# The tail of a two-layer decoder, its two batches in step or one behind the other

### Which function is being tuned?

```python
# x: 2 batches x 512 tokens x 128; every stage works on the layer norm of x and adds to x
x = x + _L0_attn_ref(_layernorm(x), ...)
x = x + _L0_xattn_ref(_layernorm(x), ctx_1024, ctx_1024, mask, ...)
x = x + _L0_ffn_ref(_layernorm(x), ...)     # causal attention, then the first mixture: 8 experts, 256 wide, GELU
x = x + _L1_attn_ref(_layernorm(x))         # divergence attention
x = x + _L1_xattn_ref(_layernorm(x), ctx_1024, ...)
x = x + _L1_ffn_ref(_layernorm(x), ...)     # the second mixture: 8 experts, 512 wide, SiLU

def _L1_attn_ref(x):
    logp = jax.nn.log_softmax(x, axis=-1)
    p = jnp.exp(logp)
    neg_ent = jnp.sum(p * logp, axis=-1)
    cross = jnp.einsum('bid,bjd->bij', p, logp)
    attn = jax.nn.softmax(-(neg_ent[:, :, None] - cross), axis=-1)
    return jnp.einsum('bij,bjd->bid', attn, x)

def _L1_xattn_ref(q_in, k_v, Wq, bq, Wk, bk, Wv, bv):   # 154 context rows
    q = q_in @ Wq + bq; k = k_v @ Wk + bk; v = k_v @ Wv + bv
    attn = jax.nn.softmax(jnp.einsum('bid,bjd->bij', q, k) * SCALE, axis=-1)
    return jnp.einsum('bij,bjd->bid', attn, v)
```

### Which lines change?

The tail is no longer gone through stage by stage. Batch 0's divergence attention is put between the first mixture's experts of batch 1; batch 0's cross-attention and batch 1's divergence attention up to the transposed weights stand between the mixtures; batch 1's weighted sum and cross-attention stand among the second mixture's experts of batch 0. The divergence attention now has two banks for each batch instead of four more for its scores, and one set of row tiles for both batches in place of one for each; `down` runs two experts behind `hidden` in the last part of the first mixture. The 50 filler matmuls ahead of the divergence attention become 16, and others are placed anew. The diff, cut to TensorE's list, ScalarE's and VectorE's; the functions called are the loop bodies of before, taken apart by batch:

```diff
-        a_p, a_lp = ([wide[:, 4 * b + i, :]... for b in range(NB)] for i in range(2))
-        a_pT, a_lpT = ([wide[:, 4 * b + i, :] for b in range(NB)] for i in (2, 3))
+        a_p, a_lp = (qk_b[:, 0, i]... for i in range(2))
+        a_pT, a_lpT = (qk_b[:, 1, i]... for i in range(2))
+        pair = [(bank[0], bank[1]), (bank[6], bank[7])]
 # TensorE
+            def divergences(b, some):
+                S = lambda name: sem(f"d_{name}")
+                for t in some:
+                    if t == 0:
+                        pe.wait_ge(S("t_ready"), 2 * (b + 1))
+                    if t >= 2:
+                        pe.wait_ge(S("e_ready"), NT * b + t - 1)
+                    mm(pair[b][t % 2][:], a_pT[:, t * P:t * P + P], a_lpT, start=True, stop=True)\
+                        .then_inc(S("s_full"), 1)
+            def experts_0():
+                transpose_z(3, 0)
+                ...
+                for g in range(NB * E):
+                    hidden(3, g)
+                    ...
+                    if 1 <= g <= E:
+                        down(3, g - 1)
+                    ...
+                    if g == E + 5:
+                        turn_rows(0)
+                    if g == E + 6:
+                        divergences(0, (0, 1))
+                    if g == E + 7:
+                        turn_weights(0, (0, 1))
+                    if g >= E + 2:
+                        down(3, g - 2)
+                    if g == E + 6:
+                        divergences(0, (2, 3))
+                    if g == E + 7:
+                        turn_weights(0, (2, 3))
+                down(3, NB * E - 2)
+                weighted_rows(0)
+                down(3, NB * E - 1)
+            def between_experts():
+                keep_busy(16, bank[2])
+                turn_z(5, 0)
+                keep_busy(2, bank[2])
+                queries(0)
+                keep_busy(2, bank[2])
+                context_scores(0)
+                keep_busy(6, bank[2])
+                turn_context(0)
+                keep_busy(3, bank[2])
+                context_values(0)
+                turn_rows(1)
+                keep_busy(4, bank[2])
+                divergences(1, range(NT))
+                turn_weights(1, (0, 1))
+                turn_z(6, 0)
+                turn_weights(1, (2, 3))
+            def experts_1():
+                loaded(pe, "l1r")
                 router_input(0)
+                loaded(pe, "moe1")
                 for g in range(NB * E + 1):
+                    if g == E:
+                        pe.wait_ge(zT_ready, zt_index(6, 1) + 1)
                     if g < NB * E:
+                        hidden(6, g)
                     if g == 0:
+                        weighted_rows(1)
+                        logits(6, 0)
                     if g == 2:
+                        queries(1)
+                    if g == 4:
+                        context_values(1)
+                    if g == 6:
+                        turn_gates(0)
+                    if g == 7:
+                        second_bias(0)
                         router_input(1)
                     if g:
+                        down(6, g - 1)
                     if g == 1:
+                        pe.wait_ge(sem("m6_r_ready"), 1)
+                        turn_z(5, 1)
                     if g == 2:
+                        context_scores(1)
+                    if g == 3:
+                        turn_context(1)
+                    if g == 5:
+                        turn_z(6, 1)
+                    if g == E:
+                        logits(6, 1)
+                    ...
-                keep_busy(50, bank[2])
-                ...
 # ScalarE
+            def experts_0():
+                copy_zT(3, 0)
+                exp_logits(3, 0)
+                for g in range(NB * E):
+                    if g == E + 5:
+                        copy_rows(0)
+                    if g == E + 6:
+                        weights(0)
+                        copy_weights(0, (0, 1))
+                    if g == E + 7:
+                        copy_weights(0, (2, 3))
+                    hidden(3, g)
+                    ...
+                    if g == E + 3:
+                        use_log_exp()
+                        row_sums(0)
+                        row_exps(0)
+                use_log_exp()
+            def between_experts():
+                copy_zT(5, 0)
+                queries(0)
+                context_exps(0)
+                row_sums(1)
+                copy_context(0)
+                row_exps(1)
+                copy_rows(1)
+                weights(1)
+                copy_weights(1, (0, 1))
+                copy_zT(6, 0)
+                copy_weights(1, (2, 3))
+            # experts_1: queries(1), context_exps(1) ahead of hidden(6, 3); copy_context(1) ahead of hidden(6, 4)
 # VectorE
+            def experts_0():
+                ...
+                for g in range(NB * E):
+                    add_expert(3, g)
+                    ...
+                    if g == E - 1:
+                        ...
+                        next_input(4, 0)
+                        row_maxima(0)
+                    if g == E:
+                        row_logs(0)
+                    if g == E + 1:
+                        entropies(0)
+                    if g == E + 4:
+                        invert_sums(0, sem("d_e_ready"))
+                    if g == E + 6:
+                        add_normed(4, 0, sem("d_o_full"), pair[0][0])
+                        norm_begin(0, x, True)
+                dve.sem_inc(x_added, 1)
+                norm_end(0, x, z, True, done=z_ready)
+            def between_experts():
+                dve.wait_ge(x_added, added(3, 1))
+                next_input(4, 1)
+                context_maxima(0)
+                row_maxima(1)
+                invert_sums(0, sem("c_p_ready"))
+                row_logs(1)
+                add_normed(5, 0, sem("c_o_full"), bank[0])
+                norm_begin(0, x, True)
+                entropies(1)
+                norm_end(0, x, z, True, done=z_ready)
+                dve.wait_ge(z_ready, z_count(6, 0))
+                add_residual(6, 0)
+                invert_sums(1, sem("d_e_ready"))
+                add_normed(4, 1, sem("d_o_full"), pair[1][0])
+                norm_begin(1, x, True)
+                gate_logits(6, 0)
+                norm_end(1, x, z, True, done=z_ready)
+                gates(6, 0)
+            # experts_1: context_maxima(1) after expert 1, add_normed(5, 1) and next_input(6, 1) after expert 3
```

More of the change, by code:

```diff
@@ L642, in cross_attention @@
                 last.then_inc(S("proj_full"), 1)
-            def experts(s):
-                n, fc = (0, F0) if s == 3 else (1, F1)
-                S = lambda name: sem(f"m{s}_{name}")
[L649 to L667, removed]
-                    for c in range(fc):
[L669 to L710, removed]
@@ new lines, in router_input, with logits @@
+            def router_input(b):
+                S = lambda name: sem(f"m6_{name}")
+                pe.wait_ge(zT_ready, zt_index(6, b) + 1)
+                if b:
+                    pe.wait_ge(S("gT_ready"), b)
+                mm(bank[0][:], rw1[:], zT[:, b, :], start=True, stop=True).then_inc(S("r_full"), 1)
+            def logits(s, b):
+                S = lambda name: sem(f"m{s}_{name}")
+                if s == 6:
+                    pe.wait_ge(S("r_ready"), b + 1)
+                if s == 6 and b:
+                    pe.wait_ge(S("be2_added"), b)
+                if b:
+                    pe.wait_ge(S("gate_in"), b)
+                src, w = (zT[:, b, :], router) if s == 3 else (rT, rw2)
+                for t in range(NT):
+                    last = mm(bank[1][:, t * E:t * E + E], src[:, t * P:t * P + P], w[:],
+                              start=True, stop=True)
+                last.then_inc(S("logit_full"), 1)
@@ new lines, in hidden @@
+            def hidden(s, g):
+                n, fc = expert_sizes(s)
+                S = lambda name: sem(f"m{s}_{name}")
+                b, e = divmod(g, E)
+                for c in range(fc):
+                    m = g * fc + c
+                    if m >= 4:
+                        pe.wait_ge(S("h_ready"), m - 3)
+                    f = e * fc + c
+                    mm(bank[2 + m % 4][:], w1[n][:, f * P:f * P + P], zT[:, b, :],
+                       start=True, stop=True).then_inc(S("h_full"), 1)
@@ new lines, in down @@
+            def down(s, g):
+                n, fc = expert_sizes(s)
+                S = lambda name: sem(f"m{s}_{name}")
+                e = g % E
+                pe.wait_ge(S("h_ready"), (g + 1) * fc)
+                if s == 6 and g == 0:
+                    pe.wait_ge(x_added, added(4, 1))
+                if g >= 2:
+                    pe.wait_ge(S("e_done"), g - 1)
+                for t in range(NT):
+                    for c in range(fc):
```

(308 more changed lines are left out.)

277 lines of the change are left out of this document (37 added, 240 removed).

### What does the profiler show before the change?

One profiled execution on the slowest core, in us unless ns is written; L12 is line 12 of the kernel. 1 busy time (PEld: TensorE's weight loads), 2 busy tenths in 40 slices (PEclk: granted clock), 3 DMA queues, 4 the chain that ended last, 5 costly groups with the idle time before them and its releaser, 6 DMA issues. The chain is left out here.

```text
span 648.7 us, 12237 instructions
## 1 busy us (share of the span) xinstructions
PE 582.6 (90%) x4284; PEld 346.2 (53%) x4299; DVE 348.4 (54%) x1579; ACT 359.8 (55%) x861; POOL 113.9 (18%) x208
## 2 busy tenths in 40 slices
PE   8888987989989798897898898999998789999998
PEld 4534444434446344464444444677646547777677
DVE  6777775655652667448777574655434353312112
ACT  2767786747770587514778574543283454533441
POOL 3277000005550255400700001000000010000000
PEclk9998998999999999996989799999999989999999
DMA  7600000000000000025000000000000000000000
GB/s 218 202 1 2 2 2 1 3 0 2 2 1 1 2 1 1 2 70 190 2 2 3 1 2 1 1 2 1 1 2 0 1 2 0 2 1 17 0 1 18
DMA packets 9598, 12.29 MB, mean 19 GB/s; under 512 B 2361, under 2 KB 7105, under 8 KB 9281
## 3 DMA queue, kind: packets, MB, share of 16 engines
q1 hardware_dynamic: 9536, 11.50, 5.8%
HBM read 10.97 MB, written 0.52 MB: 18 GB/s over the span
## 5 line engine op out<-in xcount | busy, mean ns | idle before, releaser
L1481 DVE CUSTOM_DVE_ANT_0 rest<-bank,con 128x128 bf16<-128x128 f32 (+3 forms) x256 | 112.7, 488 | 50.5 <-PE bank L423 44.3
L952 ACT ACTIVATE pT<-bank 128x512 f32<-128x512 f32 (+1 forms) x192 | 91.3, 533 | 26.5 <-PE bank L441 26.2
L1659 DVE SCALAR_TENSOR_TENSOR x<-bank,gate,x 128x128 f32<-128x128 f32 x128 | 36.2, 345 | 107.1 <-PE bank L684 106.8
L1074 ACT ACTIVATE wide<-bank,cols 128x512 f32<-128x512 f32 x64 | 43.5, 687 | 50.9 <-PE bank L673 50.8
L684 PEld LDWEIGHTS bank<-values_x,wide 128*128 128x128 f32 x512 | 59.5, 192 | 7.2 <-issue 6.9
L423 PE MATMUL bank<-qkT 64*128 64x128 bf16 (+3 forms) x256 | 56.0, 318 | 7.7 <-DVE top L1481 4.2
L1016 ACT ACTIVATE pT<-pT,xneg 128x154 f32<-128x154 f32 x128 | 53.0, 416 | 17.7 <-DVE xneg L1538 14.6
L684 PE MATMUL bank<-values_x,wide 128*128 128x128 f32 x512 | 59.6, 275 | 0.0
L673 PE MATMUL bank<-zT,early 128*128 128x512 f32 x128 | 59.6, 609 | 0.0
L1258 POOL TENSOR_TENSOR ln_r<-ln_var,ln_pow 128x4 f32<-128x4 f32 x12 | 12.1, 1011 | 240.4 <-DVE ln_var L1303 240.4
L1538 DVE CUSTOM_DVE_ANT_0 pT<-bank,mask 128x154 f32<-128x154 f32 x128 | 35.1, 312 | 30.7 <-PE bank L576 30.3
(11 more groups left out here) (265 smaller groups left out, 980.4 us busy)
## 6 DMA issues: line engine op xcount, KB each, us to landing
early<-in_we SPq DMA_DIRECT2D x1, 2048.0 KB, 8.1
w_l<-in_w SPq DMA_DIRECT2D x1, 1024.0 KB, 6.6
x<-in_x SPq DMA_DIRECT2D x2, 256.0 KB, 3.6
early<-in_xWk SPq DMA_DIRECT2D x1, 512.0 KB, 6.3
early<-in_xWv SPq DMA_DIRECT2D x1, 512.0 KB, 7.3
early<-in_xWq SPq DMA_DIRECT2D x1, 512.0 KB, 8.1
early<-in_xWo SPq DMA_DIRECT2D x1, 512.0 KB, 7.1
con<-in_con SPq DMA_DIRECT2D x1, 384.0 KB, 4.3
```

Source lines behind the costliest of these rows:

```text
L952: af(pT[:, g % 3, hh, at:at + w], bank[4 + m % 3][:, 0:w], ACT.Exp)\
L1074: ins = af(hT[:, m % 8, :], bank[2 + m % 4][:], ACT.Silu, bias=be1[:, f:f + 1])
L1481: v.tensor_tensor_reduce(s_scr[:, i % 2, 0:w], bank[1 + n_item % 3][:, 0:w], causal[:, TOK - w:TOK], 1.0, LOWEST, ALU.add, ALU.max, top[:, ...
```

### How long did it take before?

| what | value |
|---|---|
| time, median of three runs | 649.61 us |
| the profiled execution: its own time / its span | 650.46 us / 648.7 us |
| TensorE matmul busy, share of the span | 582.6 us, 90% |
| TensorE weight load busy | 346.2 us, 53% |
| ScalarE busy | 359.8 us, 55% |
| VectorE busy | 348.4 us, 54% |
| GpSimd busy | 113.9 us, 18% |
| mean granted TensorE clock | 0.976 of full |

### What did the forecast say?

TensorE was taken to bound both mixtures, with 27.2 of the 61.1 us between them waiting. 26.5 + 10.5 + 9.7 against 61.1 gave 14.4 us less; minus 3 to 4 us, 11 us: 638.5 us, between 632.0 and 645.5.

### Did it help?

New time over old: 0.9724, so faster.

The changed kernel takes 633.33 us (median of four runs, 632.62 to 633.59) against 649.85 us before: 16.5 us less, ratio 0.9724 (95% interval 0.9679 to 0.9769). Applied to the 649.61 us that the forecast started from, that ratio is 631.7 us.

The account below looks back on a forecast made before the run.

Parts of the forecast that it names:

- The main cause: Between the mixtures: of 61.1 us on TensorE about 27.2 us are waiting; the change moves work under the mixtures, removing almost no matmul.
- The fillers: Between the mixtures: 17.8 us of TensorE's 51.73 busy us are filler matmuls, counted as waiting, leaving about 33.9 us useful.
- Work moved into the first mixture: First mixture: batch 0's divergence moves in and lengthens it by about 10.5 us.
- four busy times: Batch 0's divergence taken as half of 2.5 us of row transposes, 7.1, 4.4 and 7.4 us, about 10.5 us.
- The chain left between the mixtures: Between the mixtures: batch 0's norm through cross-attention, second norm and router, about 26.5 us, batch 1's divergence in its gaps.
- Work moved into the second mixture: Second mixture: batch 1's weighted sum and cross-attention move in and lengthen it by 9.7 us.
- The step that failed: 3 to 4 us off the gain for TensorE's waits at interleaving points (ScalarE table swaps) and lower clock after gaps.
- the sum of 14.4 us: Whole tail: 26.5 + 10.5 + 9.7 against 61.1 us between the mixtures, 14.4 us less before deductions.
- The way to the other side: Fixed-order filling stalls experts about 2 us per interleaving point, exposed chain grows to 35 us; nothing won, near 653 us.

### Why was the prediction right in its mechanism and too small in its size?

Forecast were 638.5 us (632.0 to 645.5), 11 us less than before; measured are 633.33 us, 16.5 us less. By the measured ratio of 0.9724, the 649.61 us that the forecast started from become 631.7 us, below its range.

**The main cause**, as forecast: TensorE's waiting between the two mixtures now lies under expert matmuls. Its filler and idle time there fell from 27.2 to 12.7 us, 14.5 of the 16.2 us that the tail won in the traces. Both halves of the move carry it: with batch 0's divergence attention put back behind the first mixture the kernel took 642.11 us, with batch 1's weighted sum and cross-attention put back ahead of the second it took 647.68 us, against 633.33 us with both moved and 649.85 us with neither (650.49 us beside those two).

**The fillers.** The prediction counted filler matmuls as waiting and not as work. That was right: the kernel before with 16 fillers instead of 50 took 650.49 us, as much as the unedited one in the same comparison. The missing fillers became an 8.04 us wait, followed by matmuls at half the clock.

**Work moved into the first mixture**, forecast 10.5 us (half of the prediction's four busy times is 10.7): it grew by 10.2 us, a wait of 0.46 us included.

**The chain left between the mixtures**, forecast 26.5 us: 27.5 us. Batch 1's divergence attention, as far as its transposed weights, did fit in with batch 0's chain.

**Work moved into the second mixture**, forecast 9.7 us: it grew by 7.2 us. The moved pieces take 8.6 us there, counted from the start of each to the start of the next matmul. Besides, the second mixture of before opened in a clock dip, its first eight matmuls taking 5.22 us against 3.60 us now; the prediction called this mixture full speed from a window that starts 13 us after its first matmul and leaves the dip out. Now the dip (0.79 over 8.0 us) comes earlier, on batch 1's row transposes and on four fillers. That the dip lies elsewhere in the profiled execution was not foreseen; the 1.6 us that it takes off this term are luck.

**The step that failed: 3 to 4 us taken off** the sum of 14.4 us for TensorE's waits at the interleaving points, where ScalarE swaps its function tables, and for a lower clock after the gaps. In the changed kernel those waits are 0.46 us in all, and both mixtures run at a clock of 1.00. The clock dips between them, which slows matmuls by an estimated 1.7 us, as much as the dip of before; but in the kernel with batch 1's half put back the same pieces ran without a dip and were only 0.56 us faster, as TensorE then waited for ScalarE. The table swaps are there, and so is the work of VectorE, but `down` runs two experts behind `hidden` where the divergence is laid in, so TensorE has one expert's work more in hand, about 3.5 us by the starts in its timeline (1.72 us of `hidden`, 1.78 us of `down`). The prediction took the waits from ScalarE's swaps and did not set that reserve against them. With one expert of lag in place of two, nothing else changed, TensorE waited 2.72, 3.12 and 0.73 us there and the kernel took 644.31 us. Without the deduction the sum is 14.4 us; with the 2.5 us too many in the second mixture, the 0.3 us too many in the first and the 1.0 us too few between them it is the 16.2 us that the tail won. So the deduction is 3.4 us of the miss, and the second mixture's term most of the rest.

**The way to the other side**, stalls of 2 us at each interleaving point and a chain of 35 us, did not come. The kernel with one expert of lag shows that the stalls at least were near: two of about 3 us, with the slow matmuls behind them, made its first mixture 9.6 us longer and its median 11.0 us, still less than the kernel before. No run here shows a chain of 35 us with both halves moved.

The swaps can be read in ScalarE's timeline of the changed kernel:

```profile
444.68 0.60 ACT L1151 ACTIVATE wide<-bank 128x512 f32<-128x512 f32 x1 [0.26 <-PE bank L677]
445.30 1.28 ACT L924 ACT_TABLE_LOAD   x1
446.60 0.40 ACT L1167 ACTIVATE pT<-z,a_max 128x128 f32<-128x128 f32 x1
```

A swap costs 1.28 us here: the load starts 0.02 us after the Gelu ends, and the first exponential starts 0.02 us after the load. The Trainium skill, page "ScalarE: Activation LUTs", section "What ACT_TABLE_LOAD costs", gives about 2.66 us for a switch, half of it a drain. This trace shows the load of 1.28 us and no drain beside it, and the measurement decides.

### What carries over to other kernels?

Time that filler matmuls cover is waiting: add it to the idle time before judging what a busy engine can still win, and move one batch's dependent chain under the other batch's dense work. Between the dense pieces leave TensorE enough finished input to outlast the other engines' longest excursion; here one more expert of lag was worth 9.6 us of the first mixture. Before taking a lump off for stalls, walk the queue: ask what the engine holds in hand at that point, and when its input is ready.

### What did the runs show of the hardware?

A wait of TensorE cost more than its length. With one expert of lag, after waits of 2.72 and 3.12 us in the first mixture, the granted clock was 0.81 and 0.79 over the 9 and 8 us around them, and the 16 `down` matmuls behind each, at about half the clock (0.53 and 0.54 granted), took 3.55 and 3.51 us where 1.95 us are usual. In the kernel before with 16 fillers in place of 50, the clock behind the 8.04 us wait was 0.50 over the 3.44 us of the row transposes. The Trainium skill, page "TensorE: Matmul & The Clock Gate", section "What's actually happening", has two states of that clock, 1.2 and 2.4 GHz, the lower one behind idle time. The traces agree: 1.8 times as long is what most of that work at half speed makes.

Where the clock dips can differ between executions of the same code. In the changed kernel TensorE waits 1.41 us ahead of batch 0's weighted sum of context values, and the clock is 0.79 over the 8 us from that wait on. With batch 1's weighted sum and cross-attention put back ahead of the second mixture, all up to there is the same code; TensorE waits the same 1.41 us, and the clock stays at 1.00. So a dip that one profile shows at a short wait is not yet a cost of the kernel, and what it costs depends on whether TensorE or another engine sets the pace there: 1.6 us on a full mixture, 0.56 us on the chain between.
